# Where the mixture's weights are split, and where the last stage's weight sums are taken, in a two-layer transformer kernel

### What is the reference?

```python
x = x + xattn0(layernorm(x), ctx)   # 16 heads, low-rank additions, 4 image keys
x = x + moe(layernorm(x))           # 8 experts, top 2
x = x + xattn1(layernorm(x), ctx)   # 8 heads
x = x + ternary_ffn(layernorm(x))   # weights rounded to -1, 0, 1 times a scale

# the experts
h = gelu(einsum('nd,edh->enh', xt, w_in))     # w_in  (8, 256, 512)
o = einsum('enh,ehd->end', h, w_out)          # w_out (8, 512, 256)
y = einsum('ne,end->nd', gates, o)

# the ternary weights, three matrices of 256 x 1024
scale = 1.0 / clip(mean(abs(w)), 1e-5)
wq = clip(round(w * scale), -1, 1) / scale
```

### What was edited?

Ten of the sixteen expert weight parts are loaded one by one during steps 26 to 108 of the first attention, and GpSimd makes both halves of each in two pieces of 512 columns: a copy to float16 and a subtraction, one piece after every fourth step from step 32 on. The arrays lie in place through both blocks, so the first attention's tiles are laid out anew. In the mixture the other six parts come by two loads of 1.5 MB; ScalarE makes their high parts and VectorE their low parts, and GpSimd makes none. In the second attention the three ternary matrices are loaded ahead of the routed rows, ScalarE sums their magnitudes by `accum_out` before the query weights, and VectorE's sums leave the steps. The row statistics of batches 0 to 2 for the last stage are all taken at step G + 1 instead of at 54, 60 and G + 1. Bounding and writing of the ternary weights start earlier, and the last bound leaves the last stage.

```diff
+class ExpertWeights:
+    E, H, PARTS, EARLY = 8, 512, 16, 10
...
+    def load(self, sp, k):
+        which, e = self.part(k)
+        if k >= 2:
+            sp.wait_ge(self.split, 2 * (k - 1))
+        src = self.source(which, e)
+        sp.dma_start(self.raw[:, k % 2, :].rearrange("p (c n) -> p c n", n=src.shape[2]), src).then_inc(self.loaded[k % 2], 16)
...
+    def half_split(self, pool, j):
+        raw, hi, lo = self.half(j)
+        pool.wait_ge(self.loaded[j // 2 % 2], 16 * (j // 4 + 1))
+        pool.tensor_copy(hi, raw).then_inc(self.hi, 1)
+        pool.wait_ge(self.hi, j + 1)
+        pool.tensor_tensor(lo, raw, hi, ALU.subtract).then_inc(self.split, 1)
+
+    def load_rest(self, sp, which, rest):
+        n = (self.PARTS - self.EARLY) // 2
+        src = self.w[("w_in", "w_out")[which]][self.EARLY // 2:self.E]
+        sp.dma_start(rest[:, which * n:(which + 1) * n, :].rearrange("p e (c n) -> p e c n", n=src.shape[3]),
+                     src.rearrange("e p c n -> p e c n")).then_inc(self.rest_loaded[which], 16)
...
 class TernaryWeights:
-    LOAD_AT = {24: 0, 28: 1, 32: 2}
-    SUM_AT = (40, 42, 44, 46, 50, 52)
-    SCALE_AT = 55
+    SCALE_AT = 3
...
-        last = v.tensor_reduce(self.wsum[:, i:i + 1], self.raw[k][:, n], AX.X, ALU.add, apply_absolute_value=True)
...
+    def magnitudes(self, a):
+        for k in range(3):
+            a.wait_ge(self.loaded[k], 16)
+            last = a.activation(self.W[k][:, :], self.raw[k][:, :], ACT.Abs, accum_out=self.wsum[:, k:k + 1])
+        last.then_inc(self.sums_ready, 1)
...
 def attention(...):
-    STATS_AT = (54, 60, G + 1)
+    HALF_AT = [U + 4 * j for j in range(2 * nxt.EARLY)][:2 * nxt.EARLY] if nxt else []
+    LOAD_AT = {HALF_AT[max(2 * k - 3, 0)] + (2 if k > 1 else 2 * k - 8): k for k in range(nxt.EARLY)} if nxt else {}
...
                 load_ct(1)
+                for k in range(3):
+                    ffn.load(sp, k)
                 for s, n in routed["stored"]:
...
-                if ffn and n in ffn.LOAD_AT:
-                    ffn.load(sp, ffn.LOAD_AT[n])
...
+                if n in LOAD_AT:
+                    nxt.load(sp, LOAD_AT[n])
...
+                if n in HALF_AT:
+                    nxt.half_split(pool, HALF_AT.index(n))
...
                 for u in v_jobs[:6]:
                     high(u)
+                ffn.magnitudes(a)
                 for s, n in routed["stored"]:
                     a.wait_ge(s, n)
                 w_high("q")
...
-                if ffn and g in STATS_AT:
-                    done = STATS_AT.index(g)
-                    wait(v, pj_free, JOB["y", done, QT - 1] + 1)
-                    normal(done * QT, (done + 1) * QT, 0)
+                for done in range(B - 1):
+                    if ffn and g == G + 1:
+                        wait(v, pj_free, JOB["y", done, QT - 1] + 1)
+                        normal(done * QT, (done + 1) * QT, 0)
...
+                if ffn and g == G + 4:
+                    ffn.bound(v, 0)
+                    ffn.write(v, 0)
...
-                if ffn and g in ffn.SUM_AT:
-                    ffn.part_sum(v, ffn.SUM_AT.index(g))
...
 def mixture(...):
-            load_w(0)
-            turn_rows(0)
-            turn_rows(1)
-            load_w(1)
-            turn_rows(2)
-            turn_rows(3)
-            load_w(2)
+            for p in range(4):
+                turn_rows(p)
+            weights.load_rest(sp, 0, raw)
             for p in range(4, PAIRS):
                 turn_rows(p)
-            load_w(3)
+            weights.load_rest(sp, 1, raw)
             for b in range(B):
                 store_rows(b)
-            for k in range(4, len(LOADS)):
-                load_w(k)
...
-            pool.wait_ge(rows_split, PAIRS)
-            for k in BY_POOL:
-                W, e = PARTS[k]
-                pool.wait_ge(w_hi, k + 1)
-                pool.tensor_tensor(W[1][:, e, :, :].rearrange("p c n -> p (c n)"), raw[:, k % RAWS, :],
-                                   W[0][:, e, :, :].rearrange("p c n -> p (c n)"), ALU.subtract).then_inc(w_split, 1)
...
-            w_low(8, 2 * E)
+            for k in range(13, weights.PARTS):
+                weights.low(v, k, raw)
...
 def bit_ffn(...):
-            w.bound(v, 2)
             w.write(v, 2)
```

More of the change, by code:

```diff
@@ L100, in pool_copy, with __init__, place, sem @@
     return pool.tensor_tensor(out, in_, one[0:p, :].rearrange("p (a o) -> p a o", o=1).broadcast_to([p, m, n]), ALU.mult)
+class ExpertWeights:
+    E, H, PARTS, EARLY = 8, 512, 16, 10
+    def __init__(self, nc, tag, stats, w):
+        self.nc, self.tag, self.stats, self.w = nc, tag, stats, w
+        self.room = ExitStack()
+    def place(self):
+        def sem(name):
+            return self.stats["scope"].enter_context(self.nc.semaphore(f"{self.tag}_{name}"))
+        E, H = self.E, self.H
+        W = self.room.enter_context(self.nc.sbuf_tensor(f"{self.tag}_W", [P, E, 4, KC * H], F16))
+        self.kinds = [W[:, :, n, :] if n % 2 == 0 else W[:, :, n, :].bitcast(BF16) for n in range(4)]
+        self.WIN = [w.rearrange("p e (c n) -> p e c n", n=H) for w in self.kinds[0:2]]
+        self.WOUT = [w.rearrange("p e (c n) -> p e c n", n=D) for w in self.kinds[2:4]]
+        self.loaded = [sem(f"w_loaded{k}") for k in range(2)]
+        self.rest_loaded = [sem(f"w_rest_loaded{k}") for k in range(2)]
+        self.hi, self.split, self.split_v = sem("w_hi"), sem("w_split"), sem("w_split_v")
+    def part(self, k):
+        if k < self.EARLY:
+            return k % 2, k // 2
+        n = self.PARTS - self.EARLY
+        return (k - self.EARLY) // (n // 2), self.EARLY // 2 + (k - self.EARLY) % (n // 2)
+    def source(self, which, e):
+        return self.w[("w_in", "w_out")[which]][e]
+    def load(self, sp, k):
[4 more added lines that the diff above has]
+        sp.dma_start(self.raw[:, k % 2, :].rearrange("p (c n) -> p c n", n=src.shape[2]), src).then_inc(self.loaded[k % 2], 16)
+    def half(self, j):
+        which, e = self.part(j // 2)
+        c = slice(j % 2 * self.H, (j % 2 + 1) * self.H)
+        return self.raw[:, j // 2 % 2, c], self.kinds[2 * which][:, e, c], self.kinds[2 * which + 1][:, e, c]
+    def half_split(self, pool, j):
[9 more added lines that the diff above has]
+                     src.rearrange("e p c n -> p e c n")).then_inc(self.rest_loaded[which], 16)
+    def high(self, a, k, rest):
+        which, e = self.part(k)
+        a.wait_ge(self.rest_loaded[which], 16)
+        a.activation(self.kinds[2 * which][:, e, :], rest[:, k - self.EARLY, :], ACT.Copy).then_inc(self.hi, 1)
+    def low(self, v, k, rest):
+        which, e = self.part(k)
+        v.wait_ge(self.hi, 2 * self.EARLY + k - self.EARLY + 1)
+        v.tensor_tensor(self.kinds[2 * which + 1][:, e, :], rest[:, k - self.EARLY, :], self.kinds[2 * which][:, e, :],
+                        ALU.subtract).then_inc(self.split_v, 1)
@@ L122, in place @@
         self.W = [sb(f"W{n}", [P, 2 * H], BF16) for n in "GUD"]
-        self.ones, self.wsum = sb("ones", [P, P], F32), sb("wsum", [P, 8], F32)
+        self.ones, self.wsum = sb("ones", [P, P], F32), sb("wsum", [P, 4], F32)
         self.ws, self.wr = sb("ws", [P, 4], F32), sb("wr", [P, 4], F32)
@@ L129, in sem @@
             return self.stats["scope"].enter_context(self.nc.semaphore(f"{self.tag}_{name}"))
-        self.loaded = [turn_of(self.stats, "attn", self.nc, f"w_{n}_loaded", 16) for n in "qkv"]
+        self.loaded = [sem(f"w_loaded{k}") for k in range(3)]
         self.sums_ready, self.scale, self.rounded, self.ready = (sem(f"w_{n}") for n in ("sums_ready", "scale", "rounded", "ready"))
@@ L136, in load, with clear @@
         src = self.w[("gate", "up", "down")[k]]
[L137 to L145, removed]
-        last = v.tensor_reduce(self.wsum[:, i:i + 1], self.raw[k][:, n], AX.X, ALU.add, apply_absolute_value=True)
-        if i == 5:
-            last.then_inc(self.sums_ready, 1)
+        sp.dma_start(self.raw[k][:, :].rearrange("p (c n) -> p c n", n=src.shape[2]), src).then_inc(self.loaded[k], 16)
+    def clear(self, v):
+        v.memset(self.ones[:, :], 1.0)
+        v.memset(self.wsum[:, 3:4], 0.0).then_inc(self.sums_ready, 1)
+    def magnitudes(self, a):
[3 more added lines that the diff above has]
+        last.then_inc(self.sums_ready, 1)
     def sums(self, pe, o):
-        pe.wait_ge(self.sums_ready, 1)
-        return pe.matmul(o[:, 0:8], self.ones[:, :], self.wsum[:, :], start=True, stop=True)
+        pe.wait_ge(self.sums_ready, 2)
+        return pe.matmul(o[:, 0:4], self.ones[:, :], self.wsum[:, :], start=True, stop=True)
     def scales(self, v, o):
         self.ch = Chain(v, self.chain)
-        self.ch.link(v.tensor_reduce(self.ws[:, :], o[:, 0:8].rearrange("p (k i) -> p k i", i=2), AX.X, ALU.add))
-        self.ch.link(v.tensor_scalar(self.ws[:, :], self.ws[:, :], 1.0 / self.COUNT, EPS, ALU.mult, ALU.max))
```

(89 more changed lines are left out.)

### What did one profiled run look like?

How to read it: one execution, slowest core, us unless ns; L and a number is a source line. 1 busy time by engine, 2 the same in 40 slices (tenths; PEclk the granted TensorE clock), 3 DMA queues, 4 the chain that set the end, 5 groups by cost and what they waited for, 6 DMA issues and landing times. The chain is left out here.

```text
span 1022.4 us, 23424 instructions
## 1 busy us (share of the span) xinstructions
PE 825.1 (81%) x8736; PEld 506.0 (49%) x8808; DVE 756.6 (74%) x1541; ACT 709.0 (69%) x1179; POOL 626.7 (61%) x574
## 2 busy tenths in 40 slices
PE   3778799999999999987424999967787879875676
PEld 3534465556555656565122676622444546553243
DVE  3847887778877887775686555448989787876796
ACT  3278899889989998991441444436897868981574
POOL 1059677877787778780455666433786756872343
PEclk9989899999999999995666999978998989986798
DMA  8659999999999999993883899872999998990255
GB/s 212 235 94 159 179 173 180 177 168 175 191 170 178 172 177 170 171 180 52 213 284 78 181 186 186 161 246 46 182 195 201 217 195 133 191 172 1 45 114 130
DMA packets 504878, 167.96 MB, mean 164 GB/s; under 512 B 477728, under 2 KB 495328, under 8 KB 504736
## 3 DMA queue, kind: packets, MB, share of 16 engines
q1 hardware_dynamic: 501024, 156.25, 82.5%
q0 software_dynamic: 3744, 10.23, 3.7%
HBM read 37.04 MB, written 11.14 MB: 47 GB/s over the span
## 5 line engine op out<-in xcount | busy, mean ns | idle before, releaser
L521 POOL TENSOR_TENSOR A_PHL<-A_pr,A_PHL 128x508 f16<-128x508 f32 x256 | 293.4, 1152 | 91.7 <-ACT A_pr L802 91.3
L801 ACT ACTIVATE A_PHL<-A_ps,A_negmax 128x508 f16<-128x508 f32 x256 | 189.6, 741 | 14.4 <-DVE A_negmax L1051 12.8
L802 ACT ACTIVATE A_pr<-A_ps,A_negmax 128x508 f32<-128x508 f32 x256 | 191.3, 747 | 0.0
L521 POOL TENSOR_TENSOR C_PHL<-C_pr,C_PHL 128x512 f16<-128x512 f32 x128 | 149.7, 1177 | 58.7 <-ACT C_pr L802 58.6
L1051 DVE TENSOR_REDUCE A_negmax<-A_ps 128x2 f32<-128x1016 f32 x128 | 154.1, 1204 | 0.0
L647 PE MATMUL A_ps<-A_K,A_Q 64*128 64x512 f16 x768 | 106.5, 383 | 18.5 <-ACT A_pr L802 14.1
L665 PE MATMUL A_ps<-A_VH,A_PT 128*128 128x65 bf16 (+1 forms) x1024 | 108.2, 196 | 7.3 <-DMA A_PT<-A_PHL 7.3
L666 PE MATMUL A_ps<-A_VL,A_PT 128*128 128x64 f16 (+1 forms) x1024 | 108.1, 193 | 0.0
L667 PE MATMUL A_ps<-A_VH,A_PT 128*128 128x65 bf16 (+1 forms) x1024 | 108.1, 195 | 0.0
L665 PEld LDWEIGHTS A_ps<-A_VH,A_PT 128*128 128x128 f16 (+1 forms) x1024 | 94.9, 98 | 21.2 <-DMA A_PT<-A_PHL 9.7
L801 ACT ACTIVATE C_PHL<-C_ps,C_negmax 128x512 f16<-128x512 f32 x128 | 89.6, 700 | 21.2 <-DVE C_negmax L1051 18.7
(11 more groups left out here) (342 smaller groups left out, 2286.1 us busy)
## 6 DMA issues: line engine op xcount, KB each, us to landing
A_PT<-A_PHL SPq DMA_TRANSPOSE x256, 3.4
M_raw<-in_L_ffn_w_in SPq DMA_DIRECT2D x4, 1024.0 KB, 8.4
M_raw<-in_L_ffn_w_out SPq DMA_DIRECT2D x4, 1024.0 KB, 9.4
C_yc<-routed_rows SPq DMA_DIRECT2D x8, 512.0 KB, 5.0
M_rows<-M_xhl SPq DMA_DIRECT2D x4, 512.0 KB, 9.3
out<-X SPq DMA_DIRECT2D x16, 128.0 KB, 2.1
X<-in_x SPq DMA_DIRECT2D x1, 1536.0 KB, 13.9
ct_split<-A_CT SPq DMA_DIRECT2D x4, 384.0 KB, 2.8
```

Source lines behind the costliest of these rows:

```text
L521: pool.tensor_tensor(PHL[:, e % PRING, 1, 0:KEYS], pr[:, e % RING, 0:KEYS], PHL[:, e % PRING, 0, 0:KEYS], ALU.subtract).then_inc(pl_ready. ...
L801: a.activation(PHL[:, e % PRING, 0, 0:KEYS], o, ACT.Exp, bias=nm[:, n % 4, h:h + 1])
L802: a.activation(pr[:, e % RING, 0:KEYS], o, ACT.Exp, bias=nm[:, n % 4, h:h + 1]).then_inc(p_ready.sem, 1)
```

### What were the times without the change?

| what | value |
|---|---|
| time, three runs | 1031.1 us median, 1021.06 to 1034.74 |
| profiled execution, own time / span | 1024.15 us / 1022.4 us |
| mean granted TensorE clock | 0.912 |
| busy over the span | TensorE 825.1, VectorE 756.6, ScalarE 709.0, GpSimd 626.7 us |
| first attention, 260 to 360 us, busy of 100 | TensorE 96.36, VectorE 80.72, ScalarE 91.55, GpSimd 77.42; DMA share 1.07 |
| second attention, 800 to 900 us, busy of 100 | TensorE 83.28, VectorE 79.99, ScalarE 82.77, GpSimd 72.15; DMA share 1.00 |
| mixture's block begins / first transpose of gathered rows | 487.60 us / 549.37 us |
| GpSimd on the expert weights (L1322) | at 503.01 to 512.4, 517.39 to 519.5, 527.05 to 539.3 us |
| loads of the expert weights (L1253) | 8 of 1024 KB, median 8.4 and 9.4 us to landing |
| second attention's block begins / first score maximum | 666.24 us / 703.59 us |
| last stage's first operation | 936.81 us |

### What happened to the run time?

New time over old: 1.0116, so slower.

The changed kernel takes 1036.55 us (median, 1030.74 to 1042.99) against 1024.47 us (1019.41 to 1034.74) of the kernel before: ratio 1.0116, 95% interval 1.0081 to 1.0152. It is slower, by about 12 us. The forecast of 1029 us stood for a change of -2 us from 1031.1 us, the median of the first three runs of the kernel before; over ten runs that kernel takes 1024.47 us. The time lies in the range of 1012 to 1045 us, but it moved the other way.

What follows compares the result with a forecast made beforehand. In the first attention TensorE, busy 96%, was taken to set the pace, with little spare anywhere. Terms 7 - 8 - 6 + 5 + 1 - 1 = -2 gave 1029 us, range 1012 to 1045, within 2% at 0.80.

Steps and rivals of the forecast that it cites:

- the cost of the bursts and loads: First attention: twenty GpSimd bursts at 0.2 to 0.6 us give 4 to 12 us; +7 us taken with ten 512 KB loads.
- one price: Second attention: a GpSimd burst of 2.36 us held ScalarE up by 0.59 us, used to price the first attention's bursts.
- 36 us of bursts fit into 57 us of GpSimd's idle time: First attention: 36 us of added GpSimd work goes into about 57 us of that engine's idle time.
- The way to the other side: GpSimd and loads stall every burst 1 us, second attention's prelude 8 us late: 1053 us; slower by over 2% given 0.09.
- The mixture ahead of its experts: Mixture: -8 us, from VectorE's chain (-3.6), a cast (-1.5), a late subtraction (-1.2) and less load traffic (-1.5).
- The late subtraction that went: Mixture: one of four late subtractions goes, -1.2 us.
- The 1.5 us hoped for from less load traffic: Mixture: the transposes meet less load traffic, -1.5 us.
- The second attention's steps: Second attention: six VectorE sums of 1.21 us each and three 1 MB loads leave its steps, -6 us.
- The experts: Mixture's experts, to the last output copy: no change, 0 us.
- The tail: Second attention's tail: two groups of statistics, 2.8 us, move in, +1 us.
- the last stage: Last stage: one bound leaves it, -1 us.
- The part ahead of the second attention's steps: Three ScalarE sums ahead of query weights, 3 MB ahead of routed rows, queued projections giving some back: +5 us.

### Why was the prediction wrong?

**The main cause.** The change put twenty GpSimd bursts of 1.8 us and ten loads of 512 KB into the first attention, where the kernel before had TensorE busy for 232.3 of 240.0 us in steps 32 to 108 and ScalarE for 221.5 us. Those steps took 253.5 and 254.1 us in two executions of the changed kernel, 240.0 and 240.0 us in two of the kernel before, and 240.2 us with neither bursts nor loads and the same placement of tiles. Bursts alone made them 252.6 us, loads alone 248.0 us. This +13.5 us is more than the whole loss of 12 us. In the first pair of traces the rest comes to about nothing: +2.6 us ahead of step 0, -8.1 us in the mixture ahead of its experts, +4.1 us in the experts, +7.6 us from there to the second attention's first step, -5.9 us in its steps, +0.9 us in its tail and -1.1 us in the last stage.

**The step that failed** was the cost of the bursts and loads. The forecast had one price to go by: a GpSimd operation of 2.36 us in the second attention, beside which ScalarE had waited 0.59 us. From it the forecast took 0.2 to 0.6 us for each of twenty bursts, 4 to 12 us, and chose +7 us with the loads in it. The bursts alone cost 12.6 us, 0.63 us for each of twenty (0.66 us for the 19 that run in these steps), just above the top of that range, and the loads alone 8.0 us. The price came from a stage in which TensorE is busy for 83% of the time, and it counted only ScalarE's wait. One burst's price does not carry over: in the kernel before, the same addition ran twice in these very steps (2.35 us at 191.30 us, 2.36 us at 292.76 us), and no wait of ScalarE for GpSimd is listed there. In the first attention the changed kernel shows others: TensorE for transposed probabilities (none listed before, 6.8 us after) and ScalarE for score maxima (6.2 to 9.9 us), beside 5.4 us of ScalarE for GpSimd. The fact that 36 us of bursts fit into 57 us of GpSimd's idle time said nothing of what they would delay. The range was also not carried into the sum: with its upper end the forecast is slower (+3 us), and with the measured 13.5 us it is +4.5 us. The way to the other side (every burst stalled by 1 us, the second attention's start 8 us late) was put at 1053 us; in the forecast's own sum these terms give 1045 us.

**How the bursts cost.** It is neither one wait nor one price. The steps, cut finer, in us over the kernel before:

| steps | 32 to 40 | 40 to 56 | 56 to 64 | 64 to 72 | 72 to 88 | 88 to 96 | 96 to 108 |
|---|---|---|---|---|---|---|---|
| bursts in them | 2 | 4 | 2 | 2 | 4 | 2 | 3 |
| changed kernel | 1.8 | 4.4 | 0.0 | 1.4 | 5.1 | 0.0 | 0.9 |
| bursts alone | 1.4 | 5.1 | 0.0 | 1.1 | 5.1 | 0.0 | 0.0 |
| loads alone | 1.2 | 0.1 | 1.1 | 2.5 | 0.5 | 0.8 | 1.8 |
| TensorE busy before | 95% | 96% | 98% | 95% | 96% | 98% | 99% |

With the bursts alone, seven of them cost nothing, in steps where TensorE was busy for 98 to 99% of the time before the change. Eight cost 10.1 us, 1.3 us each, in steps 40 to 56 and 72 to 88. There VectorE's chains for the row statistics lie (in the changed kernel eight of its operations on 128 x 4 elements took 0.8 to 1.1 us each in steps 44 to 48 and 76 to 80, and none over 0.5 us before), and before the change ScalarE was busy for all of steps 48 to 56 and 80 to 88. Windows of the kernel before, steps 40 to 56 and 96 to 108:
```profile
185.21:237.84 52.63, 50.62 (x625) 30.07 (x628) 41.89 (x95) 46.88 (x84) 41.18 (x36) 1.00 1.04 172
363.84:400.90 37.06, 36.65 (x461) 21.91 (x464) 30.09 (x59) 35.49 (x64) 30.30 (x26) 1.00 1.11 172
```
and the same steps with the bursts alone:
```profile
188.72:246.43 57.71, 51.17 (x625) 29.86 (x628) 45.76 (x96) 47.50 (x84) 49.69 (x46) 1.00 0.96 161
378.56:415.65 37.09, 36.81 (x461) 21.83 (x464) 30.54 (x58) 34.54 (x63) 34.27 (x32) 1.00 1.08 170
```
With the bursts moved off the steps of the row statistics and three steps apart elsewhere, VectorE's busy time fell from 202.8 to 197.6 us (194.1 before), and steps 40 to 56 and 72 to 88 cost 3.3 us where they had cost 9.4 us. The other steps took back 5.0 us of it, and the stretch still took 252.4 us. With each burst parted into 0.61 and 1.16 us two steps apart it took 251.4 us; with two bursts joined into 3.7 us, 264.4 us. Neither a fixed slack for each burst nor a cost in proportion to the work describes all this. The two costs do not add: 12.6 and 8.0 us alone are 13.5 us together. Which wait makes a burst dear in one step and free in another is left open.

**What held.** The mixture ahead of its experts was forecast at -8 us and gave -8.1 us, from other terms in part (-9.5 us between the second executions). From the cast of the chosen experts to the row numbers it was 9.1 us shorter: beside GpSimd two operations had taken 3.11 and 2.57 us where they now take 1.27 and 0.81 us, the cast 1.76 us where it takes 0.17 us, and two one-hots of 2048 elements fell from 4.2 to 2.28 us each, which the forecast had not counted. The late subtraction that went, forecast at -1.2 us, gave -1.1 us. The 1.5 us hoped for from less load traffic did not come: the part up to the cast measured 30.1 and 32.5 us in two executions of the kernel before and 32.2 and 31.4 us in the changed one. The second attention's steps were forecast at -6 us and gave -5.9 us, but that exact match is luck: the kernel before took 207.4 and 210.5 us for them and the changed kernel 201.5 and 198.9 us. With VectorE's sums and the ternary loads back in these steps, in a kernel that splits early, they took 204.2 us in one execution. The tail, forecast at +1, gave +0.9 and +2.7 us, and the last stage, forecast at -1, gave -1.1 and -0.9 us.

**Two smaller misses.** The part ahead of the second attention's steps was forecast at +5 us and cost 7.6 us. VectorE's first use of the routed rows came 18.9 us after the block began where it had been 12.9 us, since 3 MB of ternary weights went ahead of them, and ScalarE's three sums took 5.7 us in its queue beside that. The experts, forecast unchanged, took 119.5 and 120.0 us where two executions of the kernel before had 115.4 and 116.4 us. They took 119.1 us also with neither bursts nor loads, so it is nothing that bursts or loads do in the first attention. 2.4 us of it lie in the very last output copy, which came 2.2 and 2.5 us after the one before it and comes 4.7 and 4.8 us after it now. TensorE waits there for the last transposed activations, before and after:
```profile
663.94 0.27 PE L1355 MATMUL M_ps<-M_WOUTh,M_hT 128*128 x1 [0.99 <-DMA M_hT<-M_hhl]
```
```profile
675.27 0.28 PE L1396 MATMUL M_ps<-M_W,M_hT 128*128 x1 [2.70 <-DMA M_hT<-M_hhl]
...
676.00 0.42 PE L1396 MATMUL M_ps<-M_W,M_hT 128*128 x1
```
Windows of the changed kernel just before that wait and after it:
```profile
672.00:673.00 1.00, 0.57 (x6) 0.27 (x3) 0.93 (x5) 0.00 (x0) 0.00 (x0) 1.00 1.43 205
676.00:677.00 1.00, 1.00 (x7) 0.75 (x5) 0.00 (x0) 0.00 (x0) 0.00 (x0) 0.50 0.37 131
```
After the longer wait the granted clock was 0.50, the lower of its two levels (1.2 GHz where it was 2.4 GHz), and the same matmul took 0.42 us where it had taken 0.28. Why those activations came later was not tried, nor where the other 1.7 us come from.

From the last expert's output to the end the kernel before took 356.9 and 359.5 us, and the changed one 358.5 and 357.8 us. With the second attention's half of the change undone alone it took 349.2 us in one execution, and the kernel's median was 1.0074 of the time before (1.0038 to 1.0110) where the changed kernel's is 1.0116 (1.0081 to 1.0152). So that half may cost some 4 us by the medians or 9 us by the traces. The intervals overlap and the one trace ran at a higher granted clock (0.926, the changed kernel's 0.917), so it is not settled.

**What even free splitting would have brought.** With the work in the first attention left out altogether, the kernel took 0.9983 of the time before (0.9946 to 1.0021), with one GpSimd operation of 8.6 us behind the attention's last step, which zeroes the parts that were not made. The mixture's gain (-8.1 us) stands against the experts (+4.1 us) and the longer way to the second attention's first step (+7.6 us), which together outweigh it, and the second attention's shorter steps (-5.9 us) make up the rest.

### What carries over to other kernels?

Idle time of an engine in a ring of engines is no measure of room. Here 19 bursts in one engine's idle time cost 12.6 us, yet seven of them cost nothing and eight cost 1.3 us each. So cut the stretch into its steps first, and look at which engines are full in each: the free places were those in which TensorE was busy for 98 to 99% and ScalarE for 92 to 96%, the dear ones those with a chain of small VectorE operations or with ScalarE busy throughout. That is what these traces show; no run put all bursts into the free places. Price the rest by each engine that waits for the bursting one, directly or through a DMA, add every load in the stretch, and take the upper end if the price comes from a looser stage. Cut both traces at events that they share: here that put as much as the whole loss into 76 steps. Leaving work out, with everything else in place, then tells what moved work costs from what its new layout costs.

### What was not expected of the hardware?

An undisturbed stretch of 240 us with five engines and 154 transposes repeats to 0.1 us from one execution to another; the time of the whole kernel spreads by over 1%, and the second attention's steps by 3 us.

Loads that are small in sum, eight of 512 KB in 250 us, cost 8.0 us in a stretch whose DMA share was already 1.08. The transposes show it: over these steps their time to landing went up from a median of 3.4 us (longest 5.6) before to 4.0 us (6.6) with the loads alone, and only to 3.5 us (5.5) with the bursts alone. In this order:
```profile
DMA to landing us min/median/max: 3.0/3.4/5.6
DMA to landing us min/median/max: 3.2/4.0/6.6
DMA to landing us min/median/max: 3.1/3.5/5.5
```
Over the whole first attention the median hides it (3.4 us before, 3.5 us with either). TensorE's 10.3 us of waits with the loads alone come from 13 of these transposes.

The Trainium skill, "SBUF — State Buffer", section "SBUF: two separate sides", says that a DMA cannot be slowed by a compute operation. The median landing with the bursts alone, 3.5 us beside 3.4 us, agrees with it to 0.1 us; TensorE's waits for transposes there (5.1 us) fit transposes issued late by GpSimd, which no run here isolates.
